# Free PSUM banks for the first unit's Q and V, and a new order of routing weights and tile metadata

**Profile.** How to read it: one execution, slowest core, us unless ns; L and a number is a source line. 1 busy time by engine, 2 the same in 40 slices (tenths; PEclk the granted TensorE clock), 3 DMA queues, 4 the chain that set the end, 5 groups by cost and what they waited for, 6 DMA issues and landing times.

```text
span 872.5 us, 14007 instructions
## 1 busy us (share of the span) xinstructions
PE 794.7 (91%) x4494; PEld 572.2 (66%) x4495; DVE 511.7 (59%) x977; ACT 429.7 (49%) x972; POOL 469.2 (54%) x419
## 2 busy tenths in 40 slices
PE   3799999999988999998899999969989679999994
PEld 2567666676665667675566766544767567888883
DVE  4666566747677674767765567773546434555552
ACT  4456676636655753674665365643124223333331
POOL 5755544535556963555694244463225575666662
PEclk9999999999999999999999999999989799999998
DMA  7200003213322531321230000067996356666662
GB/s 231 84 1 1 1 1 121 97 49 111 108 73 73 169 121 49 121 98 72 73 98 1 25 25 2 1 230 300 365 336 164 98 131 163 170 174 172 169 175 50
DMA packets 42155, 98.22 MB, mean 113 GB/s; under 512 B 6096, under 2 KB 25808, under 8 KB 41072
## 3 DMA queue, kind: packets, MB, share of 16 engines
q1 hardware_dynamic: 32304, 84.31, 27.8%
q0 software_dynamic: 8640, 10.53, 6.9%
q10 hardware_dynamic: 1152, 2.62, 0.9%
HBM read 70.93 MB, written 26.51 MB: 112 GB/s over the span
## 4 chain that ended last, share of the span: by engine, by line
PE 69%; DVE 12%; ACT 6%; DMA 6%; issue 3%; POOL 2%; ACTq 0%; POOLq 0%; SPq 0%; DVEq 0%
PE proj L1327 14%; PE trans L1402 12%; PE attn_out L1391 10%; PE scores L1327 8%; PE scores L1412 8%; PE attn_out L1565 6%; PE proj L1364 5%; ACT prob L758 3%; DVE nmax L1151 3%; DMA b_up<-in_b_exp 2%; DMA out_x<-yw,idx_add 1%; DMA xg<-z_dram,idx 1%; PE scores L1557 1%; PE scores L1364 1%; DVE probT L1163 1%
## 5 line engine op out<-in xcount | busy, mean ns | idle before, releaser
L597 POOL TENSOR_TENSOR prob<-prob,rsum 128x1024 f32<-128x1024 f32 x128 | 242.1, 1896 | 252.5 <-DVE rsum L1157 251.3
L758 ACT ACTIVATE prob<-scores,nmax 128x512 f32<-128x512 f32 x256 | 174.6, 692 | 158.0 <-DVE nmax L1151 157.9
L1402 PEld LDWEIGHTS trans<-ident,prob 128*128 128x128 f32 x1024 | 116.3, 143 | 59.3 <-issue 40.6
L1151 DVE TENSOR_REDUCE nmax<-scores 128x2 f32<-128x1024 f32 x128 | 150.6, 1218 | 7.5 <-PE scores L1412 6.9
L1402 PE MATMUL trans<-ident,prob 128*128 128x128 f32 x1024 | 140.4, 280 | 8.7 <-ACT probT L766 7.7
L1327 PE MATMUL scores<-wu,xT_hi 128*128 x312 | 122.7, 435 | 6.7 <-DVE xT_lo L929 6.5
L1391 PE MATMUL attn_out<-probT,v_sb 128*64 128x512 f32 x512 | 124.3, 606 | 0.1
L1163 DVE COPY probT<-trans 128x512 f32<-128x512 f32 x128 | 88.0, 687 | 57.4 <-PE trans L1402 56.8
L681 POOL DMA_INDIRECT out_x<-yw,idx_add x39 | 62.6, 1605 | 70.7 <-ACT yw L860 46.9
L766 ACT COPY probT<-trans 128x512 f32<-128x512 f32 x128 | 76.4, 597 | 44.7 <-PE trans L1402 44.7
L1565 PE MATMUL attn_out<-w,aT 128*128 x312 | 78.0, 395 | 3.4 <-ACT aT L855 1.7
(11 more groups left out here) (187 smaller groups left out, 1368.9 us busy)
## 6 DMA issues: line engine op xcount, KB each, us to landing
b_up<-in_b_exp SPq DMA_DIRECT2D x35, 512.0 KB, 3.9
wu<-w_parts_dram SPq DMA_DIRECT2D x8, 2048.0 KB, 16.7
part_raw<-in_w_exp SPq DMA_DIRECT2D x16, 512.0 KB, 3.7
w_parts_dram<-part_hi SPq DMA_DIRECT2D x16, 512.0 KB, 3.2
w_parts_dram<-part_raw SPq DMA_DIRECT2D x16, 512.0 KB, 2.6
b_down<-in_b_exp SPq DMA_DIRECT2D x35, 128.0 KB, 3.1
w<-in_w_exp SPq DMA_DIRECT2D x2, 2048.0 KB, 9.7
z<-in_x SPq DMA_DIRECT2D x4, 512.0 KB, 6.0
```

The source lines that it names most:

```text
L597: nc.gpsimd.tensor_tensor(pv, pv, rsum[:, r, :].unsqueeze(2).broadcast_to([P, 2, S]), ALU.mult).then_inc(p_ready, 1)
L758: e = nc.scalar.activation(prob[:, g % 8, h, :], sc[:, s % 2, h, :], ACT.Exp, bias=nmax[:, g % 8, h:h + 1], scale=1.0, accum_out=ssum[:, g ...
L1151: nc.vector.tensor_reduce(nmax[:, g % 8, :], sc[:, s % 2, :, :], axis=AX.X, op=ALU.max, negate=True).then_inc(max_done, 1)
L1402: last = nc.tensor.transpose(tps[h][:, qc * P:(qc + 1) * P], prob[:, v % 2 * SLOTS + qc, h, kc * P:(kc + 1) * P], ident[:, :])
```

**Timings so far.**

- median of 3 runs: 872.6 us (872.57 to 874.91)
- the profiled execution's own time: 874.28 us
- its span: 872.5 us, mean granted TensorE clock 0.97
- TensorE matmul busy: 794.7 us (91%)
- VectorE busy: 511.7 us (59%)
- ScalarE busy: 429.7 us (49%)
- GpSimd busy: 469.2 us (54%)
- chain that ended last: PE 69%, DVE 12%, ACT 6%, DMA 6%, issue 3%, POOL 2%

**Computes.**

```python
xn = layernorm(layernorm(x)) * gamma + beta
q, k, v = xn @ w_q, ctx @ w_k, ctx @ w_v            # 16 heads of 64
attn = softmax(q * SCALE @ k.T) @ v
x = x + tanh(g_xattn) * tanh(gate) * (attn @ w_out + b_out)
z = layernorm(x)
top_v, top_i = top_k(z @ gate_w.T + gate_b, 2)
w = softmax(top_v)
h0, h1 = z @ w0[e].T + b0[e], z @ w1[e].T + b1[e]   # per chosen expert e
y[e] = (h0 * silu(h1)) @ w2[e].T + b2[e]
out = x + tanh(g_ffn) * sum_over_chosen(w * y[e])
```

**Patch.** Three things. In the first unit of the first turn, Q of the next unit is projected into the bank of the attention output (`ops`), and the two halves of the first V into the two transpose banks (`tps`), with the semaphores `v0_ready` and `v0_put` of their own; `pj` then serves only K there. In the router, the weights (with the exponential of the gap on ScalarE, moved up in its duo) come ahead of the ranks, at place "b" of unit 5 instead of its end, and after tile 3 instead of tile 4 in the last batch's copy; `ROUTE_STEPS` follows that order. In the last turn early_counts moves from the second duo of unit 6 to the first of unit 7, place_early to the second of unit 7, and early_rows behind the first duo of the drain.

```diff
--- before.py
+++ after.py
@@ -93,16 +93,16 @@
 
 
 
-ROUTE = {(4, "c"): ("best",), (4, "end"): ("second",), (5, "c"): ("ranks",), (5, "end"): ("weights", "rows")}
+ROUTE = {(4, "c"): ("best",), (4, "end"): ("second",), (5, "b"): ("weights",), (5, "c"): ("ranks",), (5, "end"): ("rows",)}
 EXP_AT = (5, 0)
-ROUTE_STEPS = {"best": 6, "second": 6, "ranks": QC + 2, "weights": 4, "rows": 2 * TOPK}
+ROUTE_STEPS = {"best": 6, "second": 6, "weights": 4, "ranks": QC + 2, "rows": 2 * TOPK}
 
 
 AFTER_TILE = {0: [("zT", 0), ("zT", 1)], 1: [("LG",)], 3: [("CT",)]}
 
 
-ROUTE_AFTER = {1: "best", 2: "second", 3: "ranks", 4: "weights", 5: "rows"}
-EXP_AFTER, OTHERS_AFTER, ENTRIES_AFTER, ROWS_AFTER, COLUMNS_AFTER = 3, 7, 6, 10, 11
+ROUTE_AFTER = {1: "best", 2: "second", 3: "weights", 4: "ranks", 5: "rows"}
+EXP_AFTER, OTHERS_AFTER, ENTRIES_AFTER, ROWS_AFTER, COLUMNS_AFTER = 2, 7, 6, 10, 11
 
 
 DRAIN = [(0, 0), (0, 1), (1, 0)]
@@ -123,7 +123,7 @@
 
     if k % 2:
         return [] if last_turn and k == PAIRS - 1 else [(0, (k + 1) % PAIRS)]
-    return [(0, 0), (1, 0)] if first and k == 0 else [(1, k)]
+    return [] if first and k == 0 else [(1, k)]
 
 
 FIRST = {"k": P, "q": P, "v": 2 * P}
@@ -347,6 +347,7 @@
         ident_ok, const_ok, blank_ok = sem("ident_ok"), sem("const_ok"), sem("blank_ok")
         blank_st = sem("blank_st")
         pj_ready, pj_free = sem("pj_ready"), sem("pj_free")
+        v0_ready, v0_put = sem("v0_ready"), sem("v0_put")
         khi_done, qhi_done = sem("khi_done"), sem("qhi_done")
         sc_ready, max_done, exp_done, recip_done, p_ready = (
             sem(n) for n in ("sc_ready", "max_done", "exp_done", "recip_done", "p_ready"))
@@ -385,6 +386,10 @@
                "q": oT[:, PAIRS // 2:, :].rearrange("p a b -> p (a b)").rearrange("p (c n) -> p c n", c=DC),
                "v": prob[:, SLOTS + 2:SLOTS + 4].rearrange("p r h s -> p (r h s)").rearrange("p (c n) -> p c n", c=DC)}
 
+        def q_bank(i, k):
+
+            return ops if isinstance(i, int) and (i, k) == (0, 0) else pj
+
         def hrows(h):
             return slice(DH * h, DH * h + DH)
 
@@ -736,10 +741,17 @@
                 act.wait_ge(pj_ready, n_pj + 1)
                 nc.scalar.mul(q_hi[:, par, :], pj[:, :], SCALE).then_inc(qhi_done, 1)
 
-            def put_v(n_pj, half, ring, pj=pj):
+            def move_v(half, ring, pj):
+                return nc.scalar.copy(v_sb[:, ring:ring + 2, 2 * half:2 * half + 2, :].rearrange("p j c d -> p c j d"),
+                                      pj[:, :].rearrange("p (c j d) -> p c j d", c=2, j=2))
+
+            def put_v(n_pj, half, ring):
                 act.wait_ge(pj_ready, n_pj + 1)
-                nc.scalar.copy(v_sb[:, ring:ring + 2, 2 * half:2 * half + 2, :].rearrange("p j c d -> p c j d"),
-                               pj[:, :].rearrange("p (c j d) -> p c j d", c=2, j=2)).then_inc(pj_free, 1)
+                move_v(half, ring, pj).then_inc(pj_free, 1)
+
+            def put_first_v(half):
+                act.wait_ge(v0_ready, half + 1)
+                move_v(half, 0, tps[half]).then_inc(v0_put, 1)
 
             def post(i, k, use):
 
@@ -780,7 +792,7 @@
                 if which == "K":
                     hi_k(pj_at(i, k, ("K",)), (k + 1) % 2)
                 else:
-                    hi_q(pj_at(i, k, ("Q",)), (k + 1) % 2)
+                    hi_q(pj_at(i, k, ("Q",)), (k + 1) % 2, q_bank(i, k))
 
             def duo(i, k, half, main=True, first=False, last_turn=False):
                 s = 2 * half
@@ -789,6 +801,8 @@
                 uses = [post_at(k, place, first, last_turn) for place in PLACES[half]] if main else [None]
                 if main:
                     exponent(i, k, s)
+                    if not first and (k, s) == EXP_AT:
+                        exp_gap(i)
                 if ahead:
                     hi_next(i, k, order_of(k)[0])
                 if main and half == 0:
@@ -803,13 +817,14 @@
                     exponent(i, k, s + 1)
                     for v_half, j in v_work(k, first, last_turn):
                         put_v(pj_at(i, k, ("V", v_half)), v_half, j % 4)
+                    if first and k == 0:
+                        put_first_v(0)
+                        put_first_v(1)
                 if ahead:
                     hi_next(i, k, order_of(k)[1])
                 if turns:
                     put_probT(i, *turns[1])
                 post(i, k, uses[-1])
-                if main and not first and (k, s) == EXP_AT:
-                    exp_gap(i)
                 if main and half == 0 and chunk_at(i, k) is not None:
                     part_high(chunk_at(i, k))
                 if main and k == 6 and not last_turn:
@@ -1190,11 +1205,10 @@
                         route(i, k, piece)
                 if last_turn and (k, half) == (6, 0):
                     steps.append(full_tiles())
-                if last_turn and (k, half) == (6, 1):
+                if last_turn and (k, half) == (7, 0):
                     steps.append(early_counts(steps[-1]))
+                if last_turn and (k, half) == (7, 1):
                     steps.append(place_early(steps[-1]))
-                if last_turn and (k, half) == (7, 0):
-                    steps.append(early_rows(steps[-1]))
 
             def x_low(i):
 
@@ -1210,7 +1224,7 @@
                 if which == "K":
                     lo_k(i * PAIRS + (k + 1), (k + 1) % 2)
                 else:
-                    lo_q(i * PAIRS + (k + 1), (k + 1) % 2)
+                    lo_q(i * PAIRS + (k + 1), (k + 1) % 2, q_bank(i, k))
 
             def duo(i, k, half, main=True, first=False, last_turn=False):
                 s = 2 * half
@@ -1252,6 +1266,8 @@
             turn(B - 1, last_turn=True)
             for k, half in DRAIN:
                 duo(B, k, half, main=False)
+                if (k, half) == (0, 0):
+                    steps.append(early_rows(steps[-1]))
 
             def landed(sems, t, j, m):
                 dve.wait_ge(sems[j % 2], m * 16 + (j // 2 * 16 + 16))
@@ -1335,14 +1351,14 @@
                 split3(pj[:, :], lambda c: wh[n][:, c, cols], lambda c: wl[n][:, c, cols],
                        lambda c: hi_v[:, c, :], lambda c: lo_v[:, c, :]).then_inc(pj_ready, 1)
 
-            def proj_v(half, j, pj=pj):
+            def proj_v(half, j, pj=pj, ready=pj_ready):
 
                 cols = slice(P * j, P * j + 2 * P)
                 for kc in range(2):
                     at = slice((2 * half + kc) * P, (2 * half + kc + 1) * P)
                     last = split3(pj[:, 2 * P * kc:2 * P * (kc + 1)], lambda c: c_hi[:, c, at], lambda c: c_lo[:, c, at],
                                   lambda c: wh["v"][:, c, cols], lambda c: wl["v"][:, c, cols])
-                last.then_inc(pj_ready, 1)
+                last.then_inc(ready, 1)
 
             def transpose_rows(src, c, to=pj):
                 for t in range(QC):
@@ -1428,14 +1444,17 @@
                     pe.wait_ge(w_rest["q"], 2 * DC)
                 if k == PAIRS - 1:
                     pe.wait_ge(bs_done, i * 2 + 3)
-                wait_pj(pj_at(i, k, ("Q",)))
-                proj_qk("q", (k + 1) % PAIRS, x_hi, x_lo)
+                if q_bank(i, k) is pj:
+                    wait_pj(pj_at(i, k, ("Q",)))
+                proj_qk("q", (k + 1) % PAIRS, x_hi, x_lo, q_bank(i, k))
 
             def next_v(i, k, first, last_turn):
 
+                if first and k == 0:
+                    pe.wait_ge(w_first["v"], 1)
+                    for v_half in range(2):
+                        proj_v(v_half, 0, tps[v_half], v0_ready)
                 for v_half, j in v_work(k, first, last_turn):
-                    if first and k == 0:
-                        pe.wait_ge(w_first["v"], 1)
                     wait_pj(pj_at(i, k, ("V", v_half)))
                     proj_v(v_half, j)
 
@@ -1478,6 +1497,8 @@
                     values(i, v, kc)
                 if main:
                     posts(i, k, "ad"[half], first, last_turn)
+                if main and first and (k, half) == (1, 0):
+                    pe.wait_ge(v0_put, 2)
                 if turns:
                     turn_over(i, *turns[0])
                 if ahead:
```

**Outcome.** New time over old: 0.995, so faster.

With the change the kernel took 869.65 us (median of 20 runs, 866.14 to 873.20); the kernel before, run beside it, took 874.74 us (median of 20, 867.39 to 877.89). The ratio over all runs is 0.995, 95% interval 0.993 to 0.997 (the two medians alone give 0.994). Of the 872.6 us that the prediction starts from, that is 4.4 us less (2.6 to 6.1), where 7.4 us were forecast. The forecast of "faster by over 0.3%" came true; the size did not, though the median lies just inside the stated range of 861.5 to 869.8 us.

A forecast was written before the change was run, and what follows sets the result against it. TensorE was taken to set the pace through the attention part (busy 91% of the span). Banks, metadata and weights summed as 872.6 - 3.0 - 3.5 - 0.9 = 865.2 us, range 861.5 to 869.8.

The forecast's parts named there:

- 3.0 us for the free PSUM banks: First unit of first turn: Q and V in free banks start unit 1's maxima near 36.6 instead of 39.62, gaining 3.0 us.
- kept because TensorE is nearly full for the rest of the turn: Rest of the first turn: the 3.0 us from the banks were claimed to last, TensorE being nearly full.
- 4.4 us were counted: Last turn: without the metadata links unit 7's maxima start near 577.1, TensorE's 5.70 us wait shrinks; 4.4 us before deductions.
- 0.9 us taken off for a stall in the new place and for shared transfers: Deduction from the metadata gain: a stall where the counts move, and expert loads sharing the DMA engines, 0.9 us.
- 3.5 predicted: Metadata move in the last turn: 4.4 us less 0.9 us, net 3.5 us gained.
- 0.9 us counted, in the wrong way: Router's weights moved ahead of the ranks in unit 5: 0.3 us in each of three turns, 0.9 us in all.
- 1.4 us out of the stretch ahead of unit 6: Weights leave the stretch ahead of unit 6's maxima, 1.4 us, but go in ahead of other maxima of unit 5.
- The way to the slower side: Multiply met in unit 7, V's bank 1.3 us later in three turns, bias loads no sooner: near 874 us; slower 0.03.

**Why the prediction was right in direction and wrong in size.**

**The main cause of the missing gain is TensorE's granted clock in the second unit of the first turn (unit 1).** The prediction counted 3.0 us for the free PSUM banks, "kept because TensorE is nearly full for the rest of the turn". That step failed. The change emptied TensorE's queue ahead of the exponentials: it was busy for 0.57 us between 38 and 41 us, was then granted 0.50 of its clock (1.2 GHz), and the next projection, the transposes and the first scores ran at half speed. Unit 1 took 16.68 us instead of 14.24. It had begun 2.0 us sooner after the first exponential than before (13.76 against 15.72 us); unit 2 came 0.5 us later (30.44 against 29.96). With fifteen useless matmuls in the waits the clock stayed at 1.00, unit 1 took 14.22 us, and unit 2 came 2.6 us sooner (27.33 us), of which 0.65 us had another source. With the banks' part undone the kernel stood at 0.9944 (0.9912 to 0.9977) of the one before, the full change at 0.995 (0.993 to 0.997): no gain of the part shows there, though such intervals would hide some 3 us. The traces are the sharper witness: from the first exponential to unit 2's the three with the free banks and empty waits took 30.17 us on the mean, the four without the free banks 29.69.

The Trainium skill ("TensorE: Matmul & The Clock Gate", section "What's actually happening") says that the half rate is the default state and that activity releases it. The traces agree: 0.50 after the empty waits, 1.00 with the waits filled.

**The 3.0 us were too much even without the clock.** The row maxima of unit 1 came 2.3 us earlier, about 0.4 of it already there at the first exponential. The prediction took VectorE's layernorm statistics ahead of them at their old length, but the last operation, on 4 columns, took 1.98 us instead of 0.76: GpSimd's four multiplies of the probabilities now ran end to end (7.45 us), and it ended with them. The Trainium skill ("SBUF — State Buffer", section "Who interferes with whom") says that VectorE and GpSimd share a pair of ports, and that of two instructions which need it the first holds it to its end. The 1.98 us, which end with the last multiply, agree.

**The metadata: mechanism right, the place where it is paid missed.** For moving the table's metadata off the way to unit 7 of the last turn 4.4 us were counted, and 0.9 us taken off for a stall in the new place and for shared transfers. The path from unit 6's third score tile to the last exponential is 4.3 us shorter (21.52 to 17.18 us) with the stall included (2.16 us beside a multiply). But from there to the first tile's result it took 39.5 to 39.9 us in the three traces without the move and 40.9 to 43.2 in the four with it, so against the 39.77 of the kernel before 1.1 to 3.5 us go back: 3.2 us were left in the profiled run of the full change and 0.9 to 1.3 in the others, against 3.5 predicted. In three of these four the table's entries and its gather together took 13.7 to 14.1 us, from the last issue to the landing, instead of 9.5 to 11.2. With the fifth expert's weights held back until the gather had landed they took 10.5 us, and the kernel waited 13.67 us for other weights. While the long gathers (6.7 to 7.0 us) were under way the DMA engines were 0.96 to 0.98 busy, against 0.24 to 0.79 beside those of at most 4.4 us. That other transfers lengthen the gather is supported by all eight traces; which of them, and why the profiled run of the full change was spared, stays open.

**The weights: 0.9 us counted, in the wrong way.** Moving the router's weights ahead of the ranks was priced at 0.3 us in each of three turns, since it takes 1.4 us out of the stretch ahead of unit 6. But half of these 1.4 us was one operation of 0.71 us, and the operation that is first in that place now takes 0.73 us. In turn 3 the stretch from unit 5 to unit 6's third tile is 0.16 us longer in every trace that has them moved, so the reordering brings nothing there. In turn 1 the stretch from unit 5 to 7 is 0.2 to 2.7 us shorter than the 36.3 us of the three traces without the move, 1.5 us on the mean of five; what differs most is how much of it TensorE spends at half clock. In the kernel before the granted clock was 0.72 and 0.74 in the windows behind its two waits, in the profiled run of the full change 1.00 and 1.00:

```profile
248.00:254.00 6.00, 4.37 (x18) 3.43 (x19) 2.52 (x7) 4.90 (x13) 3.75 (x2) 0.72 0.30 87
268.00:274.00 6.00, 3.84 (x14) 3.11 (x14) 2.76 (x6) 4.86 (x14) 3.55 (x3) 0.74 0.30 87
```

```profile
248.00:254.00 6.00, 4.13 (x26) 2.97 (x26) 3.42 (x10) 5.53 (x13) 3.75 (x2) 1.00 0.30 87
268.00:274.00 6.00, 4.97 (x30) 3.29 (x32) 4.16 (x8) 5.74 (x12) 4.67 (x3) 1.00 0.35 109
```

It is not the move that decides this. With the weights moved and nothing else TensorE waited 2.63 and 1.95 us there, as in the full change, and the same windows had 0.72 and 0.72; the stretch took 35.93 us. Where both waits were followed by half clock the move brought 0.2 to 0.4 us in turn 1. The larger gain of the full change's profiled run (33.61 us) is luck as far as the traces tell.

Adding the means of the stages gives -0.5 us for the banks, +1.4 for the weights in the three turns (luck included) and +1.6 for the metadata (61.4 us from unit 6 to the first tile without the move, 59.7 with it), before rounding 2.6 us, the low end of the measured 2.6 to 6.1. Where the rest of the 4.4 us comes from is open: the expert part alone varied from 225.5 to 235.2 us between traces, more than all these steps together.

**The way to the slower side** that the prediction named (a multiply met again in unit 7, the ranks delayed, transfers that come no sooner) was there in part: the multiply and the slow transfers are in the traces. They ate about half of the metadata's gain (1.6 us are left of the 3.5 counted) and not all of it.

**What to carry to other kernels.**

Work pulled forward on the busiest engine only pays if what then becomes its next wait gets shorter too: ask what TensorE does in the microseconds that were freed, and price the next few microseconds at both clock levels. A wait that was filled by late work can cost less than the same wait left empty. Read small steps from several traces by stage, since one execution's total moves by more than they are worth.

**What the runs showed of the hardware that was not expected.**

- Waits of 1.43 and 2.68 us with 1.07 us of transposes between them were followed by half clock. The kernel before had a wait of 2.72 us with matmuls at half speed behind it too (0.41 us instead of 0.28, granted clock 0.66 from 34 to 38 us); there only one V half ran slowly.
- Which of the similar waits are followed by half clock differs between executions: the two stretches in turn 1 (248 to 254 and 268 to 274 us) at 0.72 and 0.74 before, 1.00 and 1.00 after; with only the weights and the metadata moved 1.00 and 0.72; with only the weights moved, behind waits as long as in the full change, 0.72 and 0.72.
- Operations of VectorE on 4 to 32 columns, 0.17 to 0.2 us where no multiply ran beside them, took 1.98, 2.10, 2.16 and 2.57 us beside a GpSimd multiply. Moved, such a chain meets the next multiply.
- A gather whose landing takes at most 3.8 us with the DMA engines 0.24 to 0.47 busy took 6.7 to 7.03 us where they were 0.96 to 0.98 busy with other transfers.
